# Key and value projections of a cross-attention, issued as matmuls of 32 output rows in four column groups

## The edit

Each matmul of the projections, which gave all 128 output rows, is issued as four, one for each 32 columns of its weights, into the four groups of 32 PSUM partitions. The columns of moving data per matmul stay (512 or 65 for keys, 128 for values). For the keys the weights are `Wk`; for the values they are the context block, so the last block of 65 rows becomes matmuls of 32, 32 and 1.

```diff
         def pe_keys(u, c, bank):
             k0, n = KCH[c]
-            return PE.matmul(ps[:, bank, 0:n], w("x_wk"), ctx_sb[u][:, k0:k0 + n], start=True, stop=True)
+            for m in range(4):
+                cols = slice(32 * m, 32 * m + 32)
+                mm = PE.matmul(ps[cols, bank, 0:n], w("x_wk")[:, cols], ctx_sb[u][:, k0:k0 + n], start=True, stop=True)
+            return mm
 
         def pe_values(u, g, bank):
 
             for i in range(4 * g, min(4 * g + 4, NB)):
                 k0, n = KBL[i]
                 o = (i - 4 * g) * P
-                mm = PE.matmul(ps[0:n, bank, o:o + P], ctx_sb[u][:, k0:k0 + n], w("x_wv"), start=True, stop=True)
+                for m in range(0, n, 32):
+                    rows = min(32, n - m)
+                    mm = PE.matmul(ps[m:m + rows, bank, o:o + P], ctx_sb[u][:, k0 + m:k0 + m + rows], w("x_wv"),
+                                   start=True, stop=True)
             return mm
```

## The computation

```python
B, Nq, Nkv, Ckv, Cq, H = 32, 64, 1601, 96, 128, 16      # heads of D = 8
q = (layernorm(x) @ Wq + bq)       # (B, 64, 128) -> 16 heads
k = (key_value @ Wk + bk)          # (B, 1601, 128)
v = (key_value @ Wv + bv)          # (B, 1601, 128)
attn = softmax(clip(einsum('bhqd,bhkd->bhqk', q, k) * scale))
x = x + einsum('bhqk,bhkd->bqhd', attn, v).reshape(B, Nq, Cq) @ Wo + bo
```

## Baseline

| | before |
|---|---|
| time, median of 3 | 971.94 us (971.88 to 975.69) |
| profiled execution | 971.03 us, span 969.2 us |
| granted TensorE clock, mean | 0.944 |
| TensorE busy | 857.2 us, 88% of the span |
| ScalarE busy | 514.4 us, 53% |
| VectorE busy | 487.6 us, 50% |
| key projection, line 341 | 256 records, 119.2 us busy |
| value projection, line 348 | 832 records, 123.4 us busy |
| PV, line 428 | 6656 records, 226.4 us busy |
| scores, line 460 | 3328 records, 135.6 us busy |

### Profiler output for the unedited kernel

How to read it: one execution, slowest core, us unless ns; L and a number is a source line. 1 busy time by engine, 2 the same in 40 slices (tenths; PEclk the granted TensorE clock), 3 DMA queues, 4 the chain that set the end, 5 groups by cost and what they waited for, 6 DMA issues and landing times.

```text
span 969.2 us, 29763 instructions
## 1 busy us (share of the span) xinstructions
PE 857.2 (88%) x12430; PEld 594.4 (61%) x12430; DVE 487.6 (50%) x788; ACT 514.4 (53%) x571; POOL 91.9 (9%) x70
## 2 busy tenths in 40 slices
PE   6559999999999999999999999969675679976977
PEld 4345776777777777777777777746221245456366
DVE  4504445345345345345445445228499754354564
ACT  1136776777777777777777777833400041241622
POOL 2000000000000000000000000000055520000000
PEclk9669999999999999999999999989888799997989
DMA  7698677886887786786786786400200000000001
GB/s 201 111 270 199 160 171 155 179 178 153 176 178 156 173 182 155 173 182 156 172 182 156 171 185 154 103 3 1 65 0 1 1 1 0 1 1 0 1 1 44
DMA packets 88692, 110.29 MB, mean 114 GB/s; under 512 B 10192, under 2 KB 83920, under 8 KB 88272
## 3 DMA queue, kind: packets, MB, share of 16 engines
q1 hardware_dynamic: 88528, 108.73, 49.6%
q10 hardware_dynamic: 128, 1.05, 0.9%
HBM read 79.83 MB, written 28.33 MB: 112 GB/s over the span
## 4 chain that ended last, share of the span: by engine, by line
PE 72%; DVE 14%; DMA 6%; issue 3%; SPq 3%; ACT 1%; DVEq 0%; ACTq 0%
PE PS L428 20%; PE PS L460 11%; PE PS L341 11%; PE PS L348 10%; DVE arena L1182 4%; PE PS L233 3%; DMA k_turn<-arena 3%; DVE arena L1174 3%; PE PS L403 3%; PE PS L640 2%; DMA arena<-ctx_t 2%; SPq L379 2%; PE PS L241 2%; PE PS L220 2%; PE PS L880 1%
## 5 line engine op out<-in xcount | busy, mean ns | idle before, releaser
L497 ACT ACTIVATE arena<-PS 128x1024 f32<-128x1024 f32 (+1 forms) x416 | 402.5, 1021 | 174.4 <-PE PS L460 173.8
L428 PE MATMUL PS<-arena 128*32 128x128 f32 x6656 | 226.4, 276 | 0.0
L428 PEld LDWEIGHTS PS<-arena 128*32 128x32 f32 x6656 | 170.3, 109 | 63.1 <-ACT arena L497 44.6
L395 DVE COPY arena<-PS 128x512 f32<-128x512 f32 (+1 forms) x128 | 74.1, 589 | 210.0 <-PE PS L348 210.0
L460 PE MATMUL PS<-arena 64*128 64x128 f16 (+1 forms) x3328 | 135.6, 219 | 21.1 <-issue 18.5
L460 PEld LDWEIGHTS PS<-arena 64*128 64x128 f16 (+1 forms) x3328 | 97.9, 97 | 64.0 <-issue 49.5
L357 DVE TENSOR_SCALAR arena<-PS,WA 128x512 f16<-128x512 f32 (+1 forms) x128 | 81.0, 633 | 100.7 <-PE PS L341 100.7
L341 PE MATMUL PS<-arena,WA 96*128 96x512 f32 (+1 forms) x256 | 119.2, 571 | 10.8 <-DMA arena<-ctx_t 10.2
L348 PE MATMUL PS<-WA,arena 96*128 96x128 f32 (+1 forms) x832 | 123.4, 291 | 1.6 <-DVE QT L1107 1.6
L348 PEld LDWEIGHTS PS<-WA,arena 96*128 96x128 f32 (+1 forms) x832 | 100.6, 190 | 14.0 <-DVE QT L1107 2.5
L409 POOL TENSOR_TENSOR arena<-arena,WA 128x512 f16<-128x512 f32 x32 | 33.3, 1043 | 571.8 <-PE PS L428 519.7
(11 more groups left out here) (182 smaller groups left out, 696.6 us busy)
## 6 DMA issues: line engine op xcount, KB each, us to landing
arena<-k_turn SPq DMA_DIRECT2D x256, 128.0 KB, 3.5
arena<-ctx_t SPq DMA_DIRECT2D x32, 600.4 KB, 5.5
arena<-k_turn SPq DMA_DIRECT2D x128, 144.2 KB, 4.0
k_turn<-arena SPq DMA_DIRECT2D x128, 128.0 KB, 3.0
k_turn<-arena SPq DMA_DIRECT2D x64, 144.2 KB, 2.9
WB<-w_b SPq DMA_DIRECT2D x1, 4106.5 KB, 27.4
arena<-arena SPq DMA_DIRECT2D x12, 128.0 KB, 2.4
X<-x_t SPq DMA_DIRECT2D x1, 1024.0 KB, 7.2
```

What stands on the lines that cost most here:

```text
L395: return V.tensor_copy(v_sb[u][0:rows, 4 * g:4 * g + n, :, 0:16], ps[0:rows, bank, 0:n * P].rearrange("p (n h m) -> p n h m", n=n, h=PAIRS))
L428: mm = PE.matmul(ps[32 * c:32 * c + 32, 4 + u, r * P:(r + 1) * P], v_sb[u][0:rows, i, h, :], p_sb[buf][0:rows, h * P:(h + 1) * P], start=( ...
L497: A.activation(p_sb[P_RING[NB * u + i]][0:rows, :].rearrange("p (a n) -> p a n", a=2), ps[0:rows, 2 * par:2 * par + 2, :], ACT.Exp).then_i ...
```

## A guess before measuring

TensorE was taken to bound the attention loop, busy 529.93 of 534.00 us. Long pieces gain 0.9 us per batch, short key chunks lose 0.1; net 0.8 us over 32 batches gives 25 us, so 947 us, range 931 to 968.

## Timing with the edit

The edit cost 6.2% of the run time.

| | before | after |
|---|---|---|
| time, median | 973.82 us (971.88 to 976.33) | 1033.86 us (1031.13 to 1040.03) |
| ratio to before | | 1.062, 95% interval 1.059 to 1.065 |
| span of the profiled execution | 969.2 us | 1034.1 us |
| granted TensorE clock, mean | 0.944 | 0.903 |
| packets of instruction fetch | 27 | 149 |

A forecast was written before the change was run, and what follows sets the result against it.

The forecast's parts named there:

- from 34 to 134 per batch: Projection matmul records per batch; at 0.032 us each the 65-column key chunk takes 0.25 us rather than 0.16, 0.09 us lost.
- Vector engine and DMA work stay as they are and have slack: Work outside TensorE: claimed unchanged by the change and with time to spare, so no cost was put on it.
- 0.15 was forecast: Six long key and value pieces per batch: each expected to lose 0.10 to 0.20 us, about 0.15.
- Time was there to be saved where one shape follows another: Key chunks and value groups: about 0.2 us of each is passage between shapes; the passage into PV goes.
- The way in which the prediction said it would most likely fail: Key chunks: overlap fails at 512 columns, up to 2.1 us each, 1060 us in all; slower by over 0.5% had chance 0.16.

## Afterwards

### Why the prediction was wrong

**The main cause.** The prediction forecast 947 us, and 1033.86 us was measured, where the kernel before took 973.82 us beside it. The change brings TensorE's stream in a loop turn from 1489 to 1889 instructions, and the longer turn is fetched again from memory at each of the 13 jumps back. That the length and not the shape is the cause is shown by two kernels with the same arithmetic in the same 32-column groups, the keys alone changed: with a turn of 1585 instructions the kernel took 961.92 us and 28 packets of instruction fetch, and with the key matmuls cut into four, 1873 instructions, 1074.57 us and 152 packets. The changed kernel has 149 packets, where before had 27; in the loop, from 150 to 580 us, it has 94, and before has none.

**The step that failed.** The prediction counted the added matmul records ("from 34 to 134 per batch") by the pace at which TensorE takes them, and as nothing else. It never asked where the instructions come from. No row of before hints at the cost: the fetch queue had 27 packets in the whole run, and TensorE was idle at no turn. The number that could have raised the question is the count of instructions in the loop, 27% up. In place of no cost but their pace, the runs showed 3.5 us of idle time at each jump back and some 2.5 us more behind it.

**What a fetch costs, by the rows.** At each jump back TensorE is idle for (65.2 - 19.3)/13 = 3.5 us (65.2 us is its idle time of this kind ahead of scores, 19.3 us the one such wait ahead of the loop). Behind it the granted clock is 0.50 for some 5 us: in the turn from 350 us on, the first scores, values, PV and scores take 355.69 - 350.12 = 5.57 us, and 0.57 + 1.01 + 0.88 + 0.57 = 3.03 us at full clock, so 2.5 us more go there. At ten of the 13 jumps the 5 us behind are at 0.50 throughout, at three at 0.66 to 0.68, so this is somewhat high as a mean. Thirteen times 6.0 us is 78 us. The gain of the pieces, twelve of 0.2 us in a turn, is 2.4 us, or 36 us in 15 turns at most. The difference, 42 us, is an estimate of the loss, and about two thirds of the 60 us measured. The loss does lie in these turns: from first scores to first scores, the 13 turns that begin behind a jump take 40.7 us on average, where the same turns took 36.3 us before, 57 us in all. What is left of it is not split by any run; waits for the context rose from 10.2 to 16.4 us, and VectorE's passes end the chain where two key chunks follow each other.

**A second way, on another engine.** The fetches also slow SyncE's issues. With TensorE's loop written out and no other change, the kernel of before took 1023.90 us: no idle time at turns, but 12 issues took 8.4 to 8.7 us rather than 7.7, and TensorE waited 48.8 us for the context rather than 10.2. The prediction's "Vector engine and DMA work stay as they are and have slack" failed here. Before, SyncE's two groups of 12 issues and the two of 6 took 7.6 + 7.7 + 6.9 + 3.9 = 26 us of a turn of 36 us, one behind the other with the context load at their end, so a slower issue reaches TensorE. Even with the keys alone changed and no fetch in the loop, SyncE's loads of the stacked keys hold 20.8% of the chain of waits from 100 to 600 us, rather than 2.8%: the slack was small to begin with. That the fetches slow the issues shows in the single ones: in the written-out kernel those with no fetch packet under way take 0.59 us and never over 0.62 us, as before, and those that overlap one take 1.0 us on average and up to 2.0 us. Why a fetch has this effect was not isolated. Writing the loop out therefore does not help: the changed kernel took 1044.73 us in that form, 21 us more than the kernel of before in it, which is not split.

**The steps that held.** The pieces gained: a key chunk with its PV went from 2.07 to 1.87 us and a value group with its PV from 2.10 to 1.89 us, 0.2 us each, where 0.15 was forecast. Time was there to be saved where one shape follows another, and part of it was PV's own (1.01 to 0.88 us). The Trainium skill, in "TensorEngine Tiling (Array Packing)", section "Tiling Modes", says: "Changing tiling mode (not just tile) drains the TensorE". These rows agree in that a piece in PV's own mode, with one change of mode less, costs 0.2 us less; the drain itself is no row. The way in which the prediction said it would most likely fail, TensorE's queue held up by 512-column matmuls in column groups, at 1060 us, did not come: eight such records took 0.99 us, less than the 1.06 us of before, and not 2.1 us. That 1033.86 us lies not far from the 1060 us is chance. With the keys alone changed the kernel is in fact 1.1% faster, 961.92 us.

**The rule of the fetch.** The Trainium skill, in "Runtime: NRT & Kernel Launch", section "Instruction fetch mechanics", gives TensorE room for 2048 instructions, refilled in blocks of 256, and says that a jump to a target out of the window waits for its fetch. The trace of the changed kernel agrees in kind: 13 waits, one for each jump. In size they draw the line lower: a turn of 1585 instructions (the keys alone changed) is not fetched again, and one of 1793 (the values alone) is. Whether the place of the loop in the stream moves this line was not tried. And each jump costs (149 - 27 - 5)/13 = 9 packets, where 149 and 27 are the packets of the changed kernel and of before, and 5 is the estimate for the longer code outside the loop's repeats at 253 instructions to a packet: with 1889/253 = 7.5 packets in a turn, the whole turn is fetched, not what exceeds the room. The same section of the Trainium skill has the fetch of a stream without jumps as mostly hidden; here, with the kernel of before written out and 73 more packets, it took 52 us more, and the measurement decides.

### What to carry to other kernels

A change that splits matmuls must be counted in instructions of the loop body as well as in time on the array. Here 1585 in a TensorE turn were free, 1793 cost about 100 us and 1889, with the keys' gain in it, 60 us. The page tells which it is in one line, the packets of the instruction queue: some 27 where the turn stays, some 150 where 13 jumps fetch it again. Where only part of such a change fits, take the part with the most gain per instruction: the keys paid 96 instructions for six faster pieces, the values 304 for six.

### What the runs showed of the hardware

- A TensorE turn of 1793, 1873 or 1889 instructions is fetched anew at each jump back, about 9 packets of some 253 instructions, with 3.5 us of idle time and about 5 us at the 1.2 GHz level behind it (about 9 us with the keys alone changed and their matmuls cut into four, where a second wait followed). Turns of 1489 and 1585 are not.
- A stream without jumps is not free either: 73 more packets of fetch went with 52 us more. The loss showed on SyncE's issues (0.6 us each, and 1.0 us on average where one overlaps a fetch) and then as TensorE's wait for the context, not as a wait at the turn.
- 400 added instructions of TensorE in a turn that only look at a semaphore long reached took the kernel from 971.92 to 1486.18 us. Pieces had 25 of them behind each, and 1.3 or 2.4 us of idle time there. They are far from free, though part of this is the fetch.
- Four f32 matmuls of 512 columns in four column groups take 0.99 us, and 16 of 128 columns 1.01 to 1.02 us; one full-array matmul took 1.06 us. Each is the time that a key chunk holds the chain, the passage from the scores in it.
